# Pair 0's two layer-norm sums as eight accumulating matmuls each, in place of sums made ready on VectorE and GpSimd

## The chip, the cores and the metric

One Trainium2 chip; the program runs on all 8 cores. Each core has its own 4 of the 32 images and nothing is exchanged between cores. The metric is the device time in microseconds of the slowest core. Engines are called TensorE (PE in the rows), VectorE (DVE), ScalarE (ACT), GpSimd (POOL) and SyncE (SP, which here only issues loads and stores).

## The reference, cut to what matters

```python
h = tok(A_abslog, A_phase, x, 1024)            # 2 Re( C' @ exp(dtA t) ): (32 images, 64 tokens, 1024 features)
h = h + attn(layernorm(h), wq, wk, wv, wo)     # rotary, causal softmax, 32 heads
h = h + ffn(layernorm(h), qweight, lut4, lut8, bias)   # 4-bit codebook weights here

def layernorm(x, eps=1e-5):                    # over the 1024 features, no scale and no shift
    m = mean(x, -1); v = var(x, -1)
    return (x - m) / sqrt(v + eps)
```

The change is in the first `layernorm` alone: in the mean of h and the mean of h squared over the 1024 features of each token.

## The kernel before, in words

**Layout.** A core has 4 images of 64 tokens, 256 tokens. Features lie on the partitions: `resid` is [128 partitions, J = 8 blocks, 256 tokens], 1024 features in all. A sum over the features of a token is therefore a sum over 8 blocks and 128 partitions. TensorE makes the sum over partitions with a 128x128 matrix `ones` that holds 1/1024; the result is the mean, repeated on every partition.

**Mixing.** The first stage makes h with float32 matmuls in four chunks of 16 token positions (`mix`, L460 to L474), each in two parts. VectorE and GpSimd make the operands part by part (L1100 to L1103, L1289 to L1292). ScalarE copies each chunk from PSUM to `resid` (`take_mix`, L750; semaphore `mix_copied`) and writes its squares to `square` (`squared`).

**Pairs.** Two chunks make a pair g: the first 32 positions of each of the 4 images are pair 0, the last 32 pair 1. So one pair is 128 tokens. Pair 0's first norm begins while pair 1 is still being mixed.

**The sums of pair 0.** The mean: VectorE adds the 8 blocks with one reduction (L1106) into `presums[:, 0]`, and TensorE multiplies that by `ones` in one matmul, which stands in the last mixing part ahead of position 12 of 16 (L467, `FIRST_SUMS_AT`). The squares: GpSimd adds the 8 blocks in three steps, 4, 2 and 1 blocks wide (L1294 to L1301), into `presums[:, 1]`; TensorE multiplies that by `ones` behind the mixing (L494). **The sums of pair 1** have no such help: TensorE runs eight matmuls for each, one a block, that accumulate in PSUM (`second_pair_sums`, L481 to L487).

**What waits for the sums.** VectorE copies the mean (L1060, `mean1_ready`), takes the variance (L1067, L1068), and ScalarE its root (L766). GpSimd subtracts the mean from the pair (`centre`, L1327, four parts; it waits for `mean1_ready`), VectorE multiplies by 1/std (`normalise`, L1077), ScalarE writes the f16 high half of the result (L772), VectorE the low half (L1082), and TensorE starts the first product with a pair as soon as its first part is there (L525).

**Each engine works its queue in order.** VectorE, behind the mixing: the reduction of L1106, piece 0's low half (L1024), the exclusive-or of the codebook words (L1091), mean and variance of pair 0, piece 1's low half (L1024), then for both pairs normalising and low halves with pair 1's mean and variance in between, piece 4's low half (L1024), and the rotary steps with the codebook's match planes (L1094) and one-hot rows (L1033). GpSimd: the three additions, centring of pair 0, low halves of pieces 2 and 3 (L1309), centring of pair 1, the low halves of pieces 5 and on. ScalarE: the copies of the chunks, root and high halves of pair 0, high halves of pieces 4 and 5 (L705, L708), root and high halves of pair 1, then pieces 6, 7, ... between the products' rows.

**Weight pieces.** The attention weights come as 32 pieces of 512 KB through 4 stage buffers. A piece is loaded, ScalarE makes its high half, VectorE (pieces 0, 1 and 4) or GpSimd (the others) its low half, and only then SyncE issues the load of the piece four further on (L437 to L439), in order.

The lines of the change and of what calls it:

Of the kernel before, what the change touches and what calls it, by code (L numbers as in the profile page):

```python
# [19 lines left out]
ALU, ACT, AX = mybir.AluOpType, mybir.ActivationFunctionType, mybir.AxisListType  # L20
# [3 lines left out]
IMAGES, T, N, L = 32 // CORES, 64, 64, 1024  # L24
# [3 lines left out]
J = L // P  # L28
# [3 lines left out]
CHUNKS = 4  # L32
# [31 lines left out]
PAIR = 2 * HC  # L64
# [106 lines left out]
def build(nc, a, out):  # L171
    ctx = ExitStack()
    with ctx:
        def sb(name, shape, dt):
            return ctx.enter_context(nc.sbuf_tensor("s_" + name, shape, dt))

        def carver(region, words):
# [18 lines left out]
        resid = sb("resid", [P, J, TOKENS], F32)  # L196
# [3 lines left out]
        ones = sb("ones", [P, P], F32)  # L200
# [46 lines left out]
        cg2 = cg[:, 1]  # L247
        tail = A(F32, 4 * PAIR * IMAGES)
        cg_i = tail.rearrange("p (s t i) -> p s t i", s=2, t=T)
        mean1, presums = (tail[:, k * 2 * PAIR * IMAGES:(k + 1) * 2 * PAIR * IMAGES].rearrange("p (g n) -> p g n", g=2) for k in range(2))  # L250

        var = c_in.rearrange("p s t i -> p (s t i)")[:, 0:TOKENS].rearrange("p (g n) -> p g n", g=2)
        square, centred = (turns_at[:, k * 2 * J * IMAGES * PAIR:(k + 1) * 2 * J * IMAGES * PAIR].rearrange(
            "p (g j i h) -> p g j i h", g=2, j=J, i=IMAGES) for k in range(2))
# [33 lines left out]
        LN1 = [[b[g][:, 0:PAIR * IMAGES] for g in range(2)] for b in (TR, D)]  # L288
# [4 lines left out]
        S = {n: ctx.enter_context(nc.semaphore(n)) for n in (  # L293

            "ab_loaded const_loaded consti_loaded c_loaded words_loaded lut_loaded top_loaded "
            "w_loaded_0 w_loaded_1 w_loaded_2 w_loaded_3 "

            "w_hi w_lo_dve w_lo_pool masks_ready ready_consts "

            "dve_step pool_step u_ready u_abs a_logs logs_ready exped a_turned turned turned_abs sined grown cg_ready "  # L300

            "w1_ready w2_ready first_ready cross_ready table_ready mixed mix_copied squared "

            "presums_ready presum_squares mean_pe sum_pe mean1_ready ln1_step var_ready rstd_ready centred xn_ready "
            "x_hi x_lo x_ordered "

            "prod_pe scaled rotated qk_pe qk_hi qk_lo v_zero v_hi v_lo "
# [67 lines left out]
        def pair_of(v, g):  # L375

            return v.rearrange("p j (i h) -> p j i h", h=T)[:, :, :, g * PAIR:(g + 1) * PAIR]
# [75 lines left out]
        def _(pe):  # L453
# [6 lines left out]
            def mix(part):  # L460
                c, first, stop = MIX_PARTS[part]
                for ready in ("table_ready", "w1_ready", "w2_ready"):
                    pe.wait_ge(S[ready], part + 1)
                if c >= 2 and first == 0:
                    pe.wait_ge(S["mix_copied"], c - 1)
                for h in range(first, stop):
                    if c == CHUNKS - 1 and h == FIRST_SUMS_AT:  # L467
                        first_pair_sum(0)
                    o = MIX[c % 2][h // 8][0:HW, h % 8 * 64:(h % 8 + 1) * 64]
                    tab = table[:, c, h].rearrange("p a b -> p (a b)")  # L470
                    nc.tensor.matmul(o, tab, w1[:, c, h].rearrange("p r i -> p (r i)"), start=True, stop=False)  # L471
                    last = nc.tensor.matmul(o, tab, w2[c][:, h].rearrange("p r i -> p (r i)"), start=False, stop=True)  # L472
                    if h % 8 == 7:
                        last.then_inc(S["mixed"], 1)  # L474

            def first_pair_sum(k):

                pe.wait_ge(S[("presums_ready", "presum_squares")[k]], 1)
                nc.tensor.matmul(LN1[k][0], ones[:, :], presums[:, k], start=True, stop=True).then_inc(S[("mean_pe", "sum_pe")[k]], 1)

            def second_pair_sums():  # L481

                for k, (ready, part, sem) in enumerate((("mix_copied", pair_of(resid, 1), "mean_pe"), ("squared", square[:, 1], "sum_pe"))):
                    pe.wait_ge(S[ready], CHUNKS)
                    for j in range(J):
                        last = nc.tensor.matmul(LN1[k][1], ones[:, :], part[:, j], start=(j == 0), stop=(j == J - 1))
                    last.then_inc(S[sem], 1)  # L487

            pe.wait_ge(S["ready_consts"], 1)
            pe.wait_ge(S["grown"], 1)  # L490
            warm(WARM_UP, SC[1])
            for part in range(len(MIX_PARTS)):
                mix(part)
            first_pair_sum(1)  # L494
            second_pair_sums()

            def codebook_step(d):

# [161 lines left out]
            for k, (summed, ready, sem) in enumerate((("sum1", "h1_ready", "mean2_pe"), ("sum2", "h1_squared", "square2_pe"))):  # L660
                pe.wait_ge(S[summed], J - 3)
                nc.tensor.matmul(TR[k][:, 0:TOKENS], ones[:, :], sum12[:, k * TOKENS:(k + 1) * TOKENS], start=True, stop=False)
                for j in (J - 2, J - 1):
                    pe.wait_ge(S[ready], j + 1)
                    last = nc.tensor.matmul(TR[k][:, 0:TOKENS], ones[:, :], square2[:, j % 2] if k else resid[:, j], start=False, stop=(j == J - 1))
# [244 lines left out]
        def _(dve):  # L910
            V = nc.vector
            st = Step(dve, S["dve_step"])
# [187 lines left out]
            for part in range(1, len(MIX_PARTS)):  # L1100
# [1 line left out]
                input_first(part)  # L1102
                table_sum(part)  # L1103

            dve.wait_ge(S["mix_copied"], 2)
            V.reduce_sum(presums[:, 0].rearrange("p (i h) -> p i h", h=PAIR), pair_of(resid, 0).rearrange("p j i h -> p i h j"),  # L1106
                         AX.X).then_inc(S["presums_ready"], 1)
            for m in PIECES_FRONT[:FRONT_BEFORE_LN1]:
                piece_lo(m)
            match_first()  # L1110
# [159 lines left out]
        def _(pool):  # L1270
            Gp = nc.gpsimd
            st = Step(pool, S["pool_step"])
# [18 lines left out]
                if part >= TABLE_LEAD - 2 and part + 2 < len(MIX_PARTS):  # L1291
                    table_first(part + 2)  # L1292

            pool.wait_ge(S["squared"], 2)  # L1294
            for half in (4, 2, 1):
                dst = square[:, 0, 0:half] if half > 1 else presums[:, 1].rearrange("p (i h) -> p i h", h=PAIR).unsqueeze(1)
                ins = Gp.tensor_tensor(dst, square[:, 0, 0:half], square[:, 0, half:2 * half], ALU.add)
                if half > 1:
                    st.link(ins)
                else:  # L1300
                    ins.then_inc(S["presum_squares"], 1)  # L1301

            def piece_lo(m):
                if m in DVE_PIECES:
                    return
                u, q = m // 4, m % 4
                pool.wait_ge(S["w_hi"], m + 1)
                w = weights[:, u % SLOTS, :, 2 * q:2 * q + 2].rearrange("p s k o -> p s (k o)")
                Gp.tensor_tensor(w[:, 1], stage[:, m % STAGES], w[:, 0], ALU.subtract).then_inc(S["w_lo_pool"], 1)  # L1309
# [116 lines left out]
```

## Time and profile before

| | |
|---|---|
| time, median of 2 runs | 219.71 us (218.31 and 221.12) |
| the profiled execution's own time | 220.11 us |
| its span on the slowest core (core 6) | 218.3 us; the cores 214.2 to 218.3 |
| busy: TensorE / VectorE / ScalarE / GpSimd | 177.0 / 167.5 / 149.4 / 125.4 us |
| the chain that ended last | TensorE 39%, VectorE 21%, ScalarE 21%, GpSimd 8% |

The profile is one execution on the slowest core, with times in us from the span's start. The page cuts the span into 40 equal slices; its row of the granted TensorE clock, in tenths of full speed, reads `9999559999999996999799999999699999999999`, so it dips in slices 5 and 6 and for a moment later. Full speed is 2.4 GHz; the other level is 1.2. A row of a timeline gives start, duration, engine, line and operation, what it writes and reads, how many instructions were merged in it, and in brackets how long the engine stood idle before it and what ended that.

### The profile page before, as it was taken

To read this page: it belongs to the slowest core of one execution; us is meant where nothing else is said; L and a number is where in the kernel's file an instruction comes from. 1 tells how busy PE (TensorE), PEld (TensorE's weight loads), DVE (VectorE), ACT (ScalarE), POOL (GpSimd) and SP (SyncE) were. 2 spreads that over 40 slices of the span, in tenths; PEclk is the share of its full clock that TensorE was granted. 3 is DMA by queue.
4 is the path that set the end of the run, shared out by engine and by line. 5 is a ranking of instruction groups with operands and counts; after the bars stand their busy time and mean duration, and the time that the engine had idled before them with its cause. 6 is when DMAs were issued, how large, how long until landed. Compare 5 with 4: busy or idle time off the path is not lost.

```text
span 218.3 us, 5379 instructions; the slowest of 8 cores (214.2 to 218.3 us)
## 1 busy us (share of the span) xinstructions
PE 177.0 (81%) x2196; PEld 128.1 (59%) x2196; DVE 167.5 (77%) x292; ACT 149.4 (68%) x285; POOL 125.4 (57%) x100
## 2 busy tenths in 40 slices
PE   0025199999998778975999999895899999679995
PEld 0025199983444445542664555454789998568885
DVE  5979999987879999689797485869926664899511
ACT  7699339969886894983687999999714325725600
POOL 0023499499799889383533889898205532890000
PEclk9999559999999996999799999999699999999999
DMA  6999000118366665053115174530000000000221
GB/s 89 326 345 305 16 3 3 53 58 239 107 222 192 192 197 166 29 173 116 53 48 192 63 223 117 182 99 3 3 0 3 5 0 5 0 0 3 66 81 48
DMA packets 6936, 21.97 MB, mean 101 GB/s; under 512 B 896, under 2 KB 2560, under 8 KB 6784
## 3 DMA queue, kind: packets, MB, share of 16 engines
q1 hardware_dynamic: 6912, 21.63, 31.7%
q8 instruction: 17, 0.28, 0.5%
q14 instruction: 7, 0.06, 0.1%
HBM read 20.58 MB, written 1.05 MB: 99 GB/s over the span
## 4 chain that ended last, share of the span: by engine, by line
PE 39%; DVE 21%; ACT 21%; POOL 8%; issue 8%; DMA 2%; ACTq 0%; DVEq 0%
PE bank L611 10%; PE bank L677 7%; ACT s_stage L708 6%; PE bank L530 6%; ACT s_weights L705 6%; PE bank L509 5%; POOL s_weights L1309 4%; PE bank L471 4%; PE bank L472 4%; DVE s_wf_region L1048 3%; POOL s_work L1327 3%; DVE s_words L1033 2%; ACT s_wf_region L778 2%; DVE s_words L1094 2%; DMA s_stage<-in_w_pieces 2%
## 5 line engine op out<-in xcount | busy, mean ns | idle before, releaser
L1309 POOL TENSOR_TENSOR s_weights<-s_stage,s_weights 128x1024 f16<-128x1024 f32 x29 | 66.8, 2318 | 22.6 <-ACT s_stage L708 22.5
L530 PE MATMUL bank<-s_weights,s_x_t 128*128 128x512 f16 x192 | 49.7, 391 | 0.4 <-DVE s_x_t L1082 0.4
L778 ACT ACTIVATE s_wf_region<-bank 128x256 f16<-128x256 f32 x64 | 22.1, 387 | 17.8 <-PE bank L509 17.8
L705 ACT ACTIVATE s_weights<-s_stage 128x1024 f16<-128x1024 f32 x32 | 33.4, 1053 | 0.6 <-DMA s_stage<-in_w_pieces 0.6
L509 PEld LDWEIGHTS bank<-s_coef,s_words 128*128 128x128 fp8e4 x512 | 22.0, 100 | 18.6 <-DVE s_wf_region L1048 5.3
L708 ACT ACTIVATE s_stage<-s_stage 128x1024 f32<-128x1024 f32 x29 | 30.5, 1053 | 0.0
L509 PE MATMUL bank<-s_coef,s_words 128*128 128x64 f16 x512 | 24.2, 196 | 7.4 <-DVE s_wf_region L1048 6.3
L1048 DVE CAST_PREDICATED s_wf_region<-s_top_mask,bank 128x256 f16<-128x256 uint8 x60 | 22.3, 415 | 8.7 <-ACT s_wf_region L778 8.5
L530 PEld LDWEIGHTS bank<-s_weights,s_x_t 128*128 128x128 f16 x192 | 17.0, 100 | 15.7 <-issue 1.0
L677 PE MATMUL bank<-s_x_t,s_wf_region 128*128 128x256 f16 (+1 forms) x216 | 22.4, 261 | 3.1 <-issue 1.8
L471 PE MATMUL bank<-s_weights,s_wf_region 128*64 128x64 f32 x128 | 17.5, 241 | 6.7 <-DVE s_weights L990 6.7
L530 PE MATMUL bank<-s_weights,s_wf_region 128*128 128x512 f16 x96 | 22.8, 380 | 0.0
L677 PEld LDWEIGHTS bank<-s_x_t,s_wf_region 128*128 128x128 f16 x216 | 18.6, 98 | 5.7 <-issue 1.9
L611 PE MATMUL bank<-s_work,s_weights 128*128 128x256 f16 x192 | 21.9, 273 | 0.0
L611 PEld LDWEIGHTS bank<-s_work,s_weights 128*128 128x128 f16 x192 | 18.4, 98 | 2.2
L457 PE MATMUL bank<-s_ones 128*128 128x128 f32 x36 | 7.1, 344 | 15.3 <-DVE s_work L980 15.3
L471 PEld LDWEIGHTS bank<-s_weights,s_wf_region 128*64 128x64 f32 x128 | 14.3, 156 | 7.0 <-DVE s_wf_region L1005 6.9
L1033 DVE TENSOR_SCALAR s_words<-s_words 128x1024 int32<-128x1024 int32 x16 | 17.3, 1083 | 0.0
L1276 POOL TENSOR_TENSOR s_wf_region<-s_work 128x512 f32<-128x512 f32 x8 | 8.5, 1076 | 14.7 <-DVE s_work L980 14.7
L457 PEld LDWEIGHTS bank<-s_ones 128*128 128x128 f32 x36 | 5.9, 244 | 15.2 <-issue 15.2
L876 ACT ACTIVATE s_work<-s_resid 128x256 f32<-128x256 f32 x8 | 3.3, 417 | 16.2 <-DVE s_resid L1220 16.2
L530 PEld LDWEIGHTS bank<-s_weights,s_wf_region 128*128 128x128 f16 x96 | 8.7, 98 | 8.9
(141 smaller groups left out, 351.7 us busy)
## 6 DMA issues: line engine op xcount, KB each, us to landing
s_stage<-in_w_pieces SPq DMA_DIRECT2D x32, 512.0 KB, 3.8
s_words<-in_plane_words SPq DMA_DIRECT2D x1, 3072.0 KB, 17.5
out_h<-s_resid SPq DMA_DIRECT2D x7, 128.0 KB, 1.7
s_work<-in_c_t SPq DMA_DIRECT2D x1, 256.0 KB, 4.4
s_top_words<-in_top_words SPq DMA_DIRECT2D x1, 128.0 KB, 17.3
out_h<-s_resid SPq DMA_DIRECT2D x2, 64.0 KB, 1.5
s_const<-in_c_float SPq DMA_DIRECT2D x1, 111.0 KB, 4.2
s_work<-in_front SPq DMA_DIRECT2D x1, 82.0 KB, 1.9
```

Of the source, the lines that this page charges most:

```text
L457: nc.tensor.matmul(bank[:, 0:P], ones[:, :], ones[:, :], start=True, stop=True)
L471: nc.tensor.matmul(o, tab, w1[:, c, h].rearrange("p r i -> p (r i)"), start=True, stop=False)
L509: last = nc.tensor.matmul(view[:, g], hot[:, e % HOTS, d % 4 * 8 + g], coef[:, blk * 8 + g], start=True, stop=True)
L530: last = nc.tensor.matmul(G[n % 2][:, :], x[:, tile * P:(tile + 1) * P], weights[:, u % SLOTS, wp, k], start=(k == 0 and m == 0), stop=(k ...
L611: last = nc.tensor.matmul(SC[jo % 2][:, 0:TOKENS], weights[:, u % SLOTS, wp, k, jo % 4 * P:(jo % 4 + 1) * P], o_t[:, xp, k], start=(k == 0 ...
L677: last = nc.tensor.matmul(bank[:, cols], wf[:, wp, k, jo * P:(jo + 1) * P], x_t[:, xp, k, cols], start=(k == 0 and m == 0), stop=(k == J - ...
L705: hi = A_(weights[:, u % SLOTS, 0, 2 * q:2 * q + 2].rearrange("p k o -> p (k o)"), stage[:, m % STAGES], ACT.Copy, scale=WS)
L708: hi = A_(stage[:, m % STAGES], stage[:, m % STAGES], ACT.Copy, scale=WS)
L778: last = A_(wf[:, :, j, blk * P:(blk + 1) * P], low, ACT.Copy)
L1033: V.tensor_scalar(hot_words[:, e % HOTS], words[:, 0, w0:w0 + GROUPS * 16], shift[0], 0x40 * BYTES, shift[1], ALU.bitwise_and).then_inc(S[ ...
L1048: V.copy_predicated(wf[:, :, j, blk * P:(blk + 1) * P], top_bytes[:, j % MASKS, blk * P:(blk + 1) * P].unsqueeze(1).broadcast_to([P, 2, P] ...
L1309: Gp.tensor_tensor(w[:, 1], stage[:, m % STAGES], w[:, 0], ALU.subtract).then_inc(S["w_lo_pool"], 1)
```

## The change

`presums` and its two semaphores go. `first_pair_sum` and `second_pair_sums` become one function `pair_sum(g, k)`, which does for either pair what was done for pair 1: eight accumulating matmuls of `ones` with the 8 blocks of `resid` (k = 0) or of `square` (k = 1), behind a wait for the ScalarE copies or squares of that pair's two chunks. Pair 0's mean stands where its single matmul stood, ahead of position 12 in the last mixing part; its squares, and pair 1's two sums, follow the mixing. VectorE's reduction and GpSimd's three additions are taken out.

```diff
--- before.py
+++ after.py
@@ -247,7 +247,7 @@
         cg2 = cg[:, 1]
         tail = A(F32, 4 * PAIR * IMAGES)
         cg_i = tail.rearrange("p (s t i) -> p s t i", s=2, t=T)
-        mean1, presums = (tail[:, k * 2 * PAIR * IMAGES:(k + 1) * 2 * PAIR * IMAGES].rearrange("p (g n) -> p g n", g=2) for k in range(2))
+        mean1 = tail[:, 0:2 * PAIR * IMAGES].rearrange("p (g n) -> p g n", g=2)
 
         var = c_in.rearrange("p s t i -> p (s t i)")[:, 0:TOKENS].rearrange("p (g n) -> p g n", g=2)
         square, centred = (turns_at[:, k * 2 * J * IMAGES * PAIR:(k + 1) * 2 * J * IMAGES * PAIR].rearrange(
@@ -301,7 +301,7 @@
 
             "w1_ready w2_ready first_ready cross_ready table_ready mixed mix_copied squared "
 
-            "presums_ready presum_squares mean_pe sum_pe mean1_ready ln1_step var_ready rstd_ready centred xn_ready "
+            "mean_pe sum_pe mean1_ready ln1_step var_ready rstd_ready centred xn_ready "
             "x_hi x_lo x_ordered "
 
             "prod_pe scaled rotated qk_pe qk_hi qk_lo v_zero v_hi v_lo "
@@ -465,7 +465,7 @@
                     pe.wait_ge(S["mix_copied"], c - 1)
                 for h in range(first, stop):
                     if c == CHUNKS - 1 and h == FIRST_SUMS_AT:
-                        first_pair_sum(0)
+                        pair_sum(0, 0)
                     o = MIX[c % 2][h // 8][0:HW, h % 8 * 64:(h % 8 + 1) * 64]
                     tab = table[:, c, h].rearrange("p a b -> p (a b)")
                     nc.tensor.matmul(o, tab, w1[:, c, h].rearrange("p r i -> p (r i)"), start=True, stop=False)
@@ -473,26 +473,22 @@
                     if h % 8 == 7:
                         last.then_inc(S["mixed"], 1)
 
-            def first_pair_sum(k):
-
-                pe.wait_ge(S[("presums_ready", "presum_squares")[k]], 1)
-                nc.tensor.matmul(LN1[k][0], ones[:, :], presums[:, k], start=True, stop=True).then_inc(S[("mean_pe", "sum_pe")[k]], 1)
-
-            def second_pair_sums():
-
-                for k, (ready, part, sem) in enumerate((("mix_copied", pair_of(resid, 1), "mean_pe"), ("squared", square[:, 1], "sum_pe"))):
-                    pe.wait_ge(S[ready], CHUNKS)
-                    for j in range(J):
-                        last = nc.tensor.matmul(LN1[k][1], ones[:, :], part[:, j], start=(j == 0), stop=(j == J - 1))
-                    last.then_inc(S[sem], 1)
+            def pair_sum(g, k):
+
+                ready, part, sem = (("mix_copied", pair_of(resid, g), "mean_pe"), ("squared", square[:, g], "sum_pe"))[k]
+                pe.wait_ge(S[ready], 2 * g + 2)
+                for j in range(J):
+                    last = nc.tensor.matmul(LN1[k][g], ones[:, :], part[:, j], start=(j == 0), stop=(j == J - 1))
+                last.then_inc(S[sem], 1)
 
             pe.wait_ge(S["ready_consts"], 1)
             pe.wait_ge(S["grown"], 1)
             warm(WARM_UP, SC[1])
             for part in range(len(MIX_PARTS)):
                 mix(part)
-            first_pair_sum(1)
-            second_pair_sums()
+            pair_sum(0, 1)
+            pair_sum(1, 0)
+            pair_sum(1, 1)
 
             def codebook_step(d):
 
@@ -1102,9 +1098,6 @@
                 input_first(part)
                 table_sum(part)
 
-            dve.wait_ge(S["mix_copied"], 2)
-            V.reduce_sum(presums[:, 0].rearrange("p (i h) -> p i h", h=PAIR), pair_of(resid, 0).rearrange("p j i h -> p i h j"),
-                         AX.X).then_inc(S["presums_ready"], 1)
             for m in PIECES_FRONT[:FRONT_BEFORE_LN1]:
                 piece_lo(m)
             match_first()
@@ -1291,15 +1284,6 @@
                 if part >= TABLE_LEAD - 2 and part + 2 < len(MIX_PARTS):
                     table_first(part + 2)
 
-            pool.wait_ge(S["squared"], 2)
-            for half in (4, 2, 1):
-                dst = square[:, 0, 0:half] if half > 1 else presums[:, 1].rearrange("p (i h) -> p i h", h=PAIR).unsqueeze(1)
-                ins = Gp.tensor_tensor(dst, square[:, 0, 0:half], square[:, 0, half:2 * half], ALU.add)
-                if half > 1:
-                    st.link(ins)
-                else:
-                    ins.then_inc(S["presum_squares"], 1)
-
             def piece_lo(m):
                 if m in DVE_PIECES:
                     return
```

## Rows read from the trace of the kernel before

**Rows 1.** Cores: core, span from first to last instruction, mean granted TensorE clock.

```profile
core 1: 214.2 us, clock 0.976
...
core 2: 216.2 us, clock 0.968
...
core 3: 218.3 us, clock 0.961
...
core 6: 218.3 us, clock 0.953
```

**Rows 2.** Chain of waits, core 6, 43 to 61 us: start, duration, what.

```profile
43.86 2.77 POOL s_work L1327 x4
...
51.80 2.75 POOL s_work L1327 x4
...
57.73 3.28 DMA s_stage<-in_w_pieces
```

**Rows 3.** Chain of waits, core 0, 44 to 51 us.

```profile
44.30 0.43 PE bank L479 x2
...
46.02 1.17 DVE s_weights L1024
...
47.21 3.63 DMA s_stage<-in_w_pieces
```

**Rows 4.** Timeline of TensorE, core 6, 42 to 54 us.

```profile
42.89 0.49 PE L479 MATMUL bank<-s_work,s_ones 128*128 128x128 f32 x2
...
45.31 2.05 PE L486 MATMUL bank<-s_resid,s_ones 128*128 128x128 f32 x16 [0.44 <-ACT s_resid L758]
...
47.20 1.95 PE L486 MATMUL bank<-s_work,s_ones 128*128 128x128 f32 x16
...
48.99 5.35 PE L530 MATMUL bank<-s_weights,s_x_t 128*128 128x512 f16 x24
```

**Rows 5.** Timeline of VectorE, core 6, 38 to 54 us.

```profile
38.68 1.96 DVE L1106 TENSOR_REDUCE s_work<-s_resid 128x128 f32<-128x1024 f32 x1
...
43.49 0.29 DVE L1060 COPY s_work<-bank 128x128 f32<-128x128 f32 x1 [0.50 <-PE bank L479]
...
44.98 0.29 DVE L1067 SCALAR_TENSOR_TENSOR s_work<-bank,s_work 128x128 f32<-128x128 f32 x1 [0.88 <-PE bank L479]
...
46.18 1.53 DVE L1024 SCALAR_TENSOR_TENSOR s_weights<-s_stage,s_weights 128x1024 f16<-128x1024 f32 x1
...
53.38 0.76 DVE L1077 TENSOR_TENSOR bank<-s_work,bank 128x256 f32<-128x256 f32 x2 [1.01 <-ACT bank L766]
```

**Rows 6.** Timeline of GpSimd, core 6, 38 to 47 us.

```profile
38.08 2.63 POOL L1297 TENSOR_TENSOR s_work<-s_work 128x512 f32<-128x512 f32 x3
...
43.86 2.77 POOL L1327 TENSOR_TENSOR s_work<-s_resid,s_work 128x256 f32<-128x256 f32 x4 [3.15 <-DVE s_work L1060]
```

**Rows 7.** Timelines of GpSimd and VectorE, core 1, 54 to 58 us.

```profile
54.07 2.12 POOL L1309 TENSOR_TENSOR s_weights<-s_stage,s_weights 128x1024 f16<-128x1024 f32 x1
...
55.45 1.84 DVE L1024 SCALAR_TENSOR_TENSOR s_weights<-s_stage,s_weights 128x1024 f16<-128x1024 f32 x1
```

**Rows 8.** Timelines: first one-hot rows in cores 1, 2, 6; first values in 2, 6.

```profile
67.71 5.03 DVE L1033 TENSOR_SCALAR s_words<-s_words 128x1024 int32<-128x1024 int32 x2
...
69.80 5.04 DVE L1033 TENSOR_SCALAR s_words<-s_words 128x1024 int32<-128x1024 int32 x2
...
68.63 5.03 DVE L1033 TENSOR_SCALAR s_words<-s_words 128x1024 int32<-128x1024 int32 x2
...
144.31 0.63 PE L594 MATMUL bank<-s_work 128*64 128x64 f16 x24
...
146.61 0.63 PE L594 MATMUL bank<-s_work 128*64 128x64 f16 x24
```

**Rows 9.** Stretches, cores 6 and 2: length, busy by engine, clock, DMA share, GB/s.

```profile
82.00:88.00 6.00, 5.25 (x46) 3.19 (x45) 6.00 (x11) 2.91 (x7) 4.88 (x5) 0.72 0.55 175
...
82.00:88.00 6.00, 4.72 (x58) 2.94 (x59) 6.00 (x10) 4.04 (x9) 5.70 (x5) 1.00 0.57 183
```

## The prediction

> **What bounds the kernel now.** I read the spans of the cores first, then the chain of waits of the slowest core and of one fast core, then the timelines of TensorE, VectorE and GpSimd between 38 and 58 us, and last two landmarks in several cores to see whether a delay at 45 us lives on to the end.
>
> The spans show that the time is that of one core: core 6 with 218.3 us, core 2 with 216.2, core 1 with 214.2 [rows 1]. The chain of core 6 leaves TensorE with the sum for pair 0's mean and goes on through GpSimd's centring of pair 0 at 43.86, its centring of pair 1 at 51.80 and, behind VectorE's low half of weight piece 4, the load of a piece at 57.73 [rows 2]. The chain of core 0 takes another way through the same stretch: the second sum (of squares) at 44.30, VectorE's low half of piece 1, the load that this releases [rows 3], and then ScalarE's root for pair 1. So two ways run side by side: one hangs on the first sum, the other on the second. In core 6 the second way is there too: VectorE's first normalise of pair 1 at 53.38 sat 1.01 us waiting for ScalarE's root [rows 5]. TensorE itself works without a gap until its sums end, but for 0.44 us before pair 1's [rows 4].
>
> Does a delay there reach the end? VectorE's first pair of one-hot rows starts at 67.71 in core 1 and 69.80 in core 2 [rows 8], 2.09 apart; the spans are 2.0 apart [rows 1]. What is late at 68 us is late at the end. The one thing that breaks this is TensorE's clock: from the one-hot rows to the first value matmul core 2 takes 144.31 - 69.80 = 74.5 us, core 6 takes 146.61 - 68.63 = 78.0 [rows 8]; between 82 and 88 us core 6 was granted 0.72 of full speed (a mix of 2.4 and 1.2 GHz), core 2 1.00 [rows 9].
>
> **What is removed.** VectorE's reduction, 1.96 us from 38.68, and GpSimd's three additions, 2.63 us from 38.08 [rows 5, 6]. Neither is waited for: VectorE finds itself 0.50 us early at the mean, and GpSimd sits idle for 3.15 us before its centring [rows 5, 6]. I cost both at nothing. What hides them is TensorE's mixing, which ends later; if that cover were gone, VectorE's would be worth at most its 1.96 us. Behind VectorE's reduction are piece 0's low half and the exclusive-or of the codebook words; they start 1.96 us earlier and end in a longer wait for the same mean. SyncE's next load (piece 4, released by piece 0's low half) is issued as much earlier; its data wait for ScalarE, which comes to it only after pair 0's high halves. Nothing again. The load behind it, piece 5's, waits for piece 1's low half, and that moves with VectorE, below.
>
> **What is added.** Each of the two sums of pair 0 becomes eight float32 matmuls of 128x128 in place of one. Pair 1's sums are just that today: they start at 45.31 and 47.20, and what follows starts at 48.99 [rows 4]. Eight take 47.20 - 45.31 = 1.89 us, or 48.99 - 47.20 = 1.79; one is 0.236 or 0.224. I take 0.236, from the sum that reads the same strided layout; the upper end is the row's whole 2.05 over eight, 0.256. Seven more are 1.65 us (1.57 to 1.79).
>
> The new waits cost nothing: the copies and squares of pair 0 that they ask for were there at 38.68 and 38.08, when VectorE and GpSimd began to read them [rows 5, 6], and TensorE comes to the first sum at 42.89 [rows 4].
>
> Both sums stand in TensorE's queue. The first sits before the last four positions of the mixing, so the mean comes 1.65 us later (VectorE's copy at 43.49 goes to 45.14), and so do the rest of the mixing, ScalarE's last copies and the place where the second sum starts. The second adds its own 1.65: VectorE's variance goes from 44.98 to 48.28, 3.30 late. The 0.44 us gap behind it closes and pair 1's sums come some 2.9 us later; VectorE asks for them only among pair 0's normalising steps, themselves 3.3 late, so they hold up nothing new.
>
> **What then follows on VectorE.** After the variance it makes piece 1's low half, now 46.18 to 47.71, 1.53 us [rows 5]. It would be issued at 49.48. GpSimd by then has shifted by 1.65 only: its centring runs from 45.51 to 48.28 (2.77 long), and then come two weight pieces back to back. What the two engines do to each other is seen in core 1: GpSimd's piece runs from 54.07 to 56.19, VectorE's low half is issued at 55.45 and ends at 57.29 [rows 7], that is 1.10 us after GpSimd's instruction ended. Free of a weight piece it takes 1.17 [rows 3]. So it seems to wait out the running instruction of GpSimd and then to take its own 1.1 us. Here GpSimd's first piece would run from 48.28 to 50.40; VectorE's low half waits 0.92, ends at 51.50 instead of 47.71, and is 3.79 late. The bounds: from no wait at all (1.17, so 0.36 better than now) to a whole piece (2.12 + 1.10 = 3.22, 1.69 worse than now).
>
> The Trainium skill, "SBUF — State Buffer", section "Who interferes with whom", states that a VectorE instruction with two SBUF inputs and a GpSimd instruction that reads SBUF exclude each other and that the second to issue blocks until the first is done. By that rule the sum is 3.8 us; with the low half kept at its present 1.53 it would be 3.3. The 1.84 us in core 1 speak for the rule.
>
> From there all goes through in order: the load of piece 5, its high half on ScalarE, the root for pair 1, normalising, the low half of piece 4, the next load. GpSimd's centring of pair 1 needs pair 1's mean, now late by as much as VectorE, and is done before the later root asks for it.
>
> **Sum.** 1.65 + 1.65 + 0.49 = 3.8 us; with the ends of its terms 2 x 1.57 - 0.36 = 2.8 to 2 x 1.79 + 1.69 = 5.3. The profiled execution took 220.11 us (span 218.3 and 1.8 around it), so it would take 223.9. It stood 0.40 above the median of the two runs, 219.71; as a median I forecast **223.5 us**, 1.7% slower, with a range of its own from 222.3 to 225.
>
> **Rivals.**
> - *The clock spares all cores.* The gaps of TensorE move by nearly 4 us, and no core falls to the lower clock between 82 and 107 us. Then the slowest is core 2's kind: 216.2 + 3.8 + 1.8 = 221.8, or 221.4 as a median. For it: core 2 and core 1 show no such loss. Against: core 6 was not alone in this execution, core 3 ended with it at a clock as low [rows 1]. Chance 0.13.
> - *The clock falls once more, or longer.* The price of core 6's fall is 78.0 - 74.5 = 3.5 us; half of it on top gives 225.2, all of it 227. Chance 0.10.
> - *Only the first sum counts.* If the way over GpSimd is the true one and the second sum has slack in the slowest core, 1.65 us remain: 221.4. Core 6's chain speaks for it, core 0's and the 1.01 us wait for the root against [rows 2, 3, 5]. Chance 0.07.
> - *Not slower: the loads take the delay up.* Between 57.73 and 61 us the chain is the load of a weight piece [rows 2]. If that landing is set by memory and not by its issue, the delay ends there, and the time stays 219.7. It decides at the landing of the piece released by piece 4's low half: unmoved while its issue is 3 us later. Against it: the offsets of cores 1 and 2 survive [rows 1, 8]. Chance 0.06.
> - *The edit frees VectorE where it was needed* and the time falls by more than 2%. The 0.50 us wait at the mean excludes it where it would have to happen. Chance 0.02.
>
> **How the numbers follow.** The forecast has 0.62. The range of 220.9 to 225.3 takes in the forecast nearly whole, the spared clock and the single sum; it leaves out the delay taken up (0.06), the gain (0.02), most of the extra fall (0.07) and some 0.03 of the forecast's upper end. 2% is about what a measurement of this kernel can tell from no change; slower begins at 224.1. About a third of the forecast lies above it (0.20), with the extra fall (0.10): 0.30. Faster by over 2%: 0.02 and a little, 0.03. Within: 0.67.
>
> **What would show it.** In the changed profile the first sum of pair 0 should hold TensorE for about 1.9 us in the middle of the last mixing part; the mean's copy should stand at 45.1, the variance at 48.3, the low half of piece 1 should take about 2.0 us, and the first one-hot rows start 3.8 us later than in the same core before, the end likewise. GpSimd should idle near 7.4 us before centring (3.15 + 2.63 + 1.65). A mean at 45.1 with one-hot rows unmoved would make the loads rival right; a low half of 1.2 us would strike the 0.5 from the sum; a time under 221 with all these shifts in place would put it on the clock.

## The result, and the profile after

The changed kernel takes 224.99 us (median of 11 executions, 222.52 to 227.15); the kernel before, measured again beside it, 220.72 us (median of 10). The ratio is 1.0196, with a 95% interval of 1.0149 to 1.0243: slower by 4.3 us, at the edge of the 2% that this kernel lets one tell from nothing. Times are medians of all executions, while those in which one die was granted a lower clock are left out of every ratio (where too few are left, none is given); in most experiments below that lower clock was so frequent behind 72 us that the kernel before itself took 223 to 229 us, so the verdicts there rest on a stretch ahead of it.

The profiled execution took 223.7 us. Its cores (span, granted clock) end between 217.8 and 221.9 us, core 4 last:

```profile
core 3: 217.8 us, clock 0.969
core 4: 221.9 us, clock 0.962
```

The page's row of the granted clock of core 4, 40 slices, shows no dip between slice 6 and slice 29:

```profile
PEclk9999559999999999999999999999589999999999
```

TensorE's timeline in core 4 (start, duration, line, operation, how many records, idle time before) answers to [rows 4]. In place of one matmul, the first sum now holds TensorE for eight, and so does the second; pair 1's sums follow without the old gap, and the product waits for VectorE instead:

```profile
43.55 2.05 PE L481 MATMUL bank<-s_resid,s_ones 128*128 128x128 f32 x16
46.61 2.05 PE L481 MATMUL bank<-s_work,s_ones 128*128 128x128 f32 x16
48.50 1.95 PE L481 MATMUL bank<-s_resid,s_ones 128*128 128x128 f32 x16
50.28 1.95 PE L481 MATMUL bank<-s_work,s_ones 128*128 128x128 f32 x16
...
53.30 5.35 PE L526 MATMUL bank<-s_weights,s_x_t 128*128 128x512 f16 x24 [1.07 <-DVE s_x_t L1078]
```

VectorE's timeline in the same core answers to [rows 5]. The freed time stands as idle time ahead of the mean (3.94 us) and the variance (2.44 us); the low half of piece 1 takes 2.07 us; the root for pair 1 is waited for 2.33 us where it was 1.01:

```profile
45.71 0.29 DVE L1056 COPY s_work<-bank 128x128 f32<-128x128 f32 x1 [3.94 <-PE bank L481]
48.77 0.29 DVE L1063 SCALAR_TENSOR_TENSOR s_work<-bank,s_work 128x128 f32<-128x128 f32 x1 [2.44 <-PE bank L481]
49.96 2.07 DVE L1020 SCALAR_TENSOR_TENSOR s_weights<-s_stage,s_weights 128x1024 f16<-128x1024 f32 x1
...
59.01 0.76 DVE L1073 TENSOR_TENSOR bank<-s_work,bank 128x256 f32<-128x256 f32 x2 [2.33 <-ACT bank L762]
```

GpSimd's answers to [rows 6], its idle time before centring pair 0 having grown from 3.15 to 7.28 us; ScalarE now waits 1.21 us for a load ahead of piece 5's high half; and SyncE has issued that load and the next one as a pair, 0.37 us apart (in the kernel before the second followed 2.0 to 2.7 us later, over the cores):

```profile
46.08 2.78 POOL L1311 TENSOR_TENSOR s_work<-s_resid,s_work 128x256 f32<-128x256 f32 x4 [7.28 <-DVE s_work L1056]
48.82 5.20 POOL L1293 TENSOR_TENSOR s_weights<-s_stage,s_weights 128x1024 f16<-128x1024 f32 x2
```

```profile
56.81 1.06 ACT L701 ACTIVATE s_weights<-s_stage 128x1024 f16<-128x1024 f32 x1 [1.21 <-DMA s_stage<-in_w_pieces]
```

```profile
52.06 0.80 SPq L439 DMA_DIRECT2D s_stage<-in_w_pieces  x2
```

The chain of waits of core 4 runs through just these: TensorE's sums, VectorE's low half, the load, ScalarE, the root, normalising.

```profile
49.96 2.08 DVE s_weights L1020
...
52.06 4.73 DMA s_stage<-in_w_pieces
```

The load stands at 4.73 us where core 0 had 3.63 before [rows 3]; over the eight cores its median goes from 3.56 to 4.60 us.

**A ruler for the experiments.** TensorE's first sum of pair 0 starts earlier or later from core to core (41.90 to 43.74 us in the changed kernel's profile), so I count from its start. The variance then stands within 0.02 us in all cores of each profile of the table; VectorE's first one-hot rows still spread over 1.0 us in the kernel before and 2.2 in the changed one, but their median came out within 0.11 us in a second profile. I read landmarks in this stretch from the timelines of all eight cores of each profile; the table has their medians, in us after the first sum's start (the low half's end, and the start of the others).

| kernel | mean copied | variance | piece 1's low half ends | root for pair 1 | first one-hot rows |
|---|---|---|---|---|---|
| before | 0.75 | 2.09 | 4.76 | 10.18 | 26.01 |
| changed | 2.16 | 5.21 | 8.48 | 15.02 | 30.56 |
| changed, second profile | 2.16 | 5.22 | 8.47 | 14.92 | 30.45 |
| mean alone by eight matmuls | 2.16 | 3.66 | 6.38 | 11.76 | 27.30 |
| squares alone by eight matmuls | 0.59 | 3.65 | 6.92 | 13.16 | 28.71 |
| removals alone | 0.59 | 2.09 | 4.81 | 10.45 | 26.08 |
| changed, low half early | 2.16 | 5.22 | - | 12.51 | 28.07 |
| changed, loads apart | 2.16 | 5.21 | 8.47 | 14.00 | 29.75 |
| changed, loads apart and no weight piece on GpSimd there | 2.17 | 5.22 | 7.57 | 12.98 | 28.55 |
| before, low half early | 0.53 | 2.09 | - | 9.39 | 25.61 |

The one-hot rows are 4.55 us later in the changed kernel, and the differences of its rows split that: 3.12 up to the variance, (8.48 - 5.21) - (4.76 - 2.09) = 0.60 in the low half, (15.02 - 8.48) - (10.18 - 4.76) = 1.12 between the low half and the root for pair 1, and -0.29 behind it. The measured 4.3 us, whose interval is 3.3 to 5.4, agree with these 4.55.

### The profile page after: what moved, and what is told of

It reads as the page before. It is cut to its first block, busy times and chain, and to the rows that moved or that the text cites. A ratio compares the mean times of both kernels' runs of the same rounds, so it can differ in the third digit from the quotient of the medians.

```text
span 221.9 us, 5431 instructions; the slowest of 8 cores (217.8 to 221.9 us)
## 1 busy us (share of the span) xinstructions
PE 178.9 (81%) x2224; PEld 129.5 (58%) x2224; DVE 165.1 (74%) x291; ACT 149.4 (67%) x285; POOL 122.2 (55%) x97
## 4 chain that ended last, share of the span: by engine, by line
PE 36%; DVE 25%; ACT 20%; issue 10%; DMA 6%; POOL 2%; DVEq 0%; ACTq 0%
PE bank L607 10%; PE bank L673 7%; ACT s_stage L704 6%; ACT s_weights L701 5%; DVE s_wf_region L1044 5%; DMA s_stage<-in_w_pieces 5%; PE bank L471 4%; PE bank L472 4%; PE bank L505 3%; DVE s_top_mask L1038 3%; PE bank L526 3%; DVE s_words L1029 2%; POOL s_weights L1293 2%; PE bank L481 2%; DVE s_weights L1020 1%
## 5 line engine op out<-in xcount | busy, mean ns | idle before, releaser
L1293 POOL TENSOR_TENSOR s_weights<-s_stage,s_weights 128x1024 f16<-128x1024 f32 x29 | 65.9, 2284 | 23.7 <-ACT s_stage L704 23.6
L526 PE MATMUL bank<-s_weights,s_x_t 128*128 128x512 f16 x192 | 47.7, 379 | 2.8 <-DVE s_x_t L1078 2.8
L505 PEld LDWEIGHTS bank<-s_coef,s_words 128*128 128x128 fp8e4 x512 | 20.7, 98 | 17.7 <-DVE s_words L1029 5.4
L505 PE MATMUL bank<-s_coef,s_words 128*128 128x64 f16 x512 | 23.3, 193 | 6.1 <-DVE s_wf_region L1044 5.0
L526 PEld LDWEIGHTS bank<-s_weights,s_x_t 128*128 128x128 f16 x192 | 16.5, 98 | 17.7 <-DVE s_x_t L1078 3.5
L1029 DVE TENSOR_SCALAR s_words<-s_words 128x1024 int32<-128x1024 int32 x16 | 19.9, 1250 | 0.0
```

The lines of the kernel that those rows point to most:

```text
L505: last = nc.tensor.matmul(view[:, g], hot[:, e % HOTS, d % 4 * 8 + g], coef[:, blk * 8 + g], start=True, stop=True)
L526: last = nc.tensor.matmul(G[n % 2][:, :], x[:, tile * P:(tile + 1) * P], weights[:, u % SLOTS, wp, k], start=(k == 0 and m == 0), stop=(k ...
L1029: V.tensor_scalar(hot_words[:, e % HOTS], words[:, 0, w0:w0 + GROUPS * 16], shift[0], 0x40 * BYTES, shift[1], ALU.bitwise_and).then_inc(S[ ...
```

## The experiments

**The mean alone.** `first_pair_sum(0)` gets the eight matmuls, VectorE's reduction goes; the squares stay as they were.

```diff
+                if k == 0:
+                    pe.wait_ge(S["mix_copied"], 2)
+                    for j in range(J):
+                        last = nc.tensor.matmul(LN1[0][0], ones[:, :], pair_of(resid, 0)[:, j], start=(j == 0), stop=(j == J - 1))
+                    last.then_inc(S["mean_pe"], 1)
+                    return
```

> Only the mean of pair 0 is summed on TensorE in eight matmuls; the squares keep GpSimd's additions and one matmul. Queue theory (each sum costs what its seven extra matmuls take, because everything behind it in TensorE's queue and VectorE's variance move): mean and variance both 1.65 us later, end 1.6 to 2.4 us later than the kernel before, about 222.5. Rival (only the first sum counts): all of the loss is here already, +4. Rival (VectorE's freed 1.96 us help): no loss or a gain.

Mean at 2.16, variance at 3.66 (2.09 before), one-hot rows 1.29 us later. Time 230.06 us beside 228.86 for the kernel before, ratio 1.0069 (1.0043 to 1.0094), which is 1.6 us. In time that is the queue theory's size; on the ruler the root for pair 1 is 1.58 late and the one-hot rows a little less, under the 1.6 that I gave as the least. The rival that puts the whole loss here falls, and so does the one that sees a gain.

**The squares alone.** The same edit for k = 1, GpSimd's additions go, VectorE's reduction stays.

> Only the squares of pair 0 are summed on TensorE in eight matmuls; the mean keeps VectorE's reduction and one matmul. Queue theory: the mean stays where it was (TensorE gives it at the same point of the mixing), the variance is 1.65 us later, the low half of piece 1 then meets GpSimd's weight piece and takes about 2 us, the load behind it meets the next load; end 1.7 to 2.9 us later than the kernel before. Rival (the way over GpSimd's centring sets the end, the second sum has slack): within 0.4 us of the kernel before.

The mean stays at 0.59 to 1.29 over the cores, the variance goes to 3.65, the one-hot rows come 2.70 us later: 1.56 up to the variance, 0.60 in the low half, 0.82 between it and the root, and -0.28 behind. Here are the two effects that follow the second sum, in core 0: the low half of 2.06 us on VectorE, and ScalarE's wait for the load behind it.

```profile
47.70 2.06 DVE L1031 SCALAR_TENSOR_TENSOR s_weights<-s_stage,s_weights 128x1024 f16<-128x1024 f32 x1
```

```profile
54.50 1.06 ACT L712 ACTIVATE s_weights<-s_stage 128x1024 f16<-128x1024 f32 x1 [1.17 <-DMA s_stage<-in_w_pieces]
```

The second sum is the dearer one, and the way over GpSimd's centring does not set the end: with the mean unmoved the rest still comes 2.70 late. The time points the other way (223.97 us beside 228.86, ratio 0.9785, 0.9756 to 0.9813); since the kernel before took 220.7 beside the changed one, 8 us less than here, and this kernel's core 1 ends at 216.8 us with 2.70 us lost ahead, it follows the clock behind 72 us, and I take nothing from it.

**The removals alone.** Reduction and additions go, and each sum keeps one matmul, on block 0.

```diff
-                pe.wait_ge(S[("presums_ready", "presum_squares")[k]], 1)
-                nc.tensor.matmul(LN1[k][0], ones[:, :], presums[:, k], start=True, stop=True).then_inc(...)
+                pe.wait_ge(S[("mix_copied", "squared")[k]], 2)
+                part = (pair_of(resid, 0), square[:, 0])[k]
+                nc.tensor.matmul(LN1[k][0], ones[:, :], part[:, 0], start=True, stop=True).then_inc(...)
```

> VectorE's reduction and GpSimd's three additions are taken out and TensorE keeps one matmul for each sum, which reads block 0 of 8 alone: seven eighths of both sums are left out. Queue theory: both removals were covered by TensorE's mixing, so the time is that of the kernel before within 0.5 us, VectorE waits some 2.5 us at the mean instead of 0.5 and GpSimd 5.8 instead of 3.15. Rival (freeing the two engines is worth something): 1 to 2 us faster.

One-hot rows at 26.08 against 26.01; 229.05 us beside 228.86, ratio 1.0007 (0.9988 to 1.0025). The two engines wait longer, if less than I expected, in core 0 thus:

```profile
42.60 0.29 DVE L1061 COPY s_work<-bank 128x128 f32<-128x128 f32 x1 [1.18 <-PE bank L480]
...
42.97 2.77 POOL L1317 TENSOR_TENSOR s_work<-s_resid,s_work 128x256 f32<-128x256 f32 x4 [4.49 <-DVE s_work L1061]
```

What was freed was worth nothing to the end. It was not quite free of effect: the mean is copied at 0.59 in every core, while before four of the eight had it at 0.89 to 1.16, VectorE being still busy. That lateness never reached the variance, which stands at 2.09 in all of them.

**The changed kernel with piece 1's low half early.**

```diff
-FRONT_BEFORE_LN1 = 1
+FRONT_BEFORE_LN1 = 2
```

> The changed kernel with one step moved on VectorE: the low half of weight piece 1 is made before the mean, in VectorE's wait of almost 4 us there, and no longer between variance and normalising. Queue theory with its two further terms (the low half of 2.07 us, lengthened by GpSimd's weight piece, and the load behind it that runs beside another one): both leave the chain, 2.1 to 3.2 us faster than the changed kernel, so 1 to 2.2 us slower than the kernel before. Rival (the loss is in the sums alone, the low half and the load are hidden): within 0.5 us of the changed kernel, some 4 us slower than before.

One-hot rows at 28.07, 2.49 us earlier than in the changed kernel and 2.06 later than before. The 2.49 are more than the low half's whole 2.07, so the load behind it was in the chain as well. Time 228.74 us beside 228.86, ratio 0.9905 (0.9867 to 0.9943); for the reason given at the squares alone I take nothing from it.

**The loads apart.**

```diff
                 if m >= STAGES:
                     wait_low(sp, m - STAGES)
+                if m == 6:
+                    sp.wait_ge(S["w_loaded_1"], 32)
```

> The changed kernel, but SyncE issues the load of weight piece 6 only when piece 5's has landed; in the changed kernel the two are issued together. From TensorE's first sum to ScalarE's root for pair 1 the kernel before takes 10.2 us, the changed one 15.0 (medians over the cores). Shared-load theory (piece 5's load takes some 1.2 us longer because it shares the way from memory with piece 6's): 13.8 to 14.0 here, first one-hot rows and end about 1 us earlier than in the changed kernel, 3 to 3.5 us slower than before. Rival (the load is long for the traffic of other cores, or ScalarE is late for another reason): 15.0 stays and nothing is gained.

The root for pair 1 comes at 14.00 in place of 15.02. In core 6's chain the load of piece 5 takes 3.86 us; in the changed kernel's core 6, issued together with the next, it took 4.62:

```profile
50.72 3.86 DMA s_stage<-in_w_pieces
```

```profile
52.01 4.62 DMA s_stage<-in_w_pieces
```

So it is long because the loads come together. SyncE works in order, so the edit holds back piece 7's load too, which the changed kernel issues 2 us after piece 5's; with the mean alone the next load also follows 2 us later, and there piece 5's took 3.1 to 4.1 us, as before. But which of the loads make it long is not shown, for the edit held the loads apart in all cores at once. In the changed kernel's core 7 the pair was issued together as well, and the first landed as soon as before:

```profile
51.67 3.63 DMA s_stage<-in_w_pieces
```

In its two profiles five cores have 4.4 to 4.8 us and three 3.2 to 4.2, and in seven of the eight neighbouring pairs (cores 0 and 1, 2 and 3, and so on) the core that issued earlier, each counted from its own start, has the shorter load. A core's own second load is therefore not enough to make the first long; the neighbour's loads may be what does, which no run tried. One-hot rows come 0.81 earlier; 228.61 us beside 228.31, with no ratio.

**And no weight piece on GpSimd there.** In addition, GpSimd makes the low halves of pieces 2 and 3 ahead of `centre(0)`.

```diff
-            for m in PIECES_FRONT[:FRONT_BEFORE_LN1]:
+            for m in PIECES_FRONT:
                 piece_lo(m)
...
             centre(0)
-            for m in PIECES_FRONT[FRONT_BEFORE_LN1:]:
-                piece_lo(m)
             centre(1)
```

> As the kernel with the loads apart, and GpSimd makes the low halves of pieces 2 and 3 in its wait of 7 us before centring pair 0, so that no weight piece runs on it when VectorE makes piece 1's. Waiting theory (VectorE's low half waits out the running GpSimd instruction, which makes 1.2 us into 2.07): the low half takes 1.2 us, the root for pair 1 comes 0.9 us sooner than with the loads apart alone. Rival (2.07 us have another cause): the low half stays near 2 us. Neither theory asks for a gain from GpSimd itself.

Piece 1's low half takes 1.16 us, and the root for pair 1 stands 1.02 sooner, at 12.98. The wait has moved to where it costs less: piece 0's low half now runs beside GpSimd's two pieces (38.06 to 42.29) and takes 4.73 us in core 0 (4.71 to 4.73 in four cores, 2.62 to 2.63 in the other four):

```profile
38.64 4.73 DVE L1022 SCALAR_TENSOR_TENSOR s_weights<-s_stage,s_weights 128x1024 f16<-128x1024 f32 x1
...
48.74 1.16 DVE L1022 SCALAR_TENSOR_TENSOR s_weights<-s_stage,s_weights 128x1024 f16<-128x1024 f32 x1
```

```profile
38.06 4.23 POOL L1295 TENSOR_TENSOR s_weights<-s_stage,s_weights 128x1024 f16<-128x1024 f32 x2
```

Time 231.27 us beside 228.31, ratio 1.0035 (0.993 to 1.0139), which does not tell the two apart.

**Both sums inside the last mixing part.** Is it TensorE's time or the place in its queue?

```diff
-                    if c == CHUNKS - 1 and h == FIRST_SUMS_AT:
-                        pair_sum(0, 0)
+                    if c == CHUNKS - 1 and h in (8, 12):
+                        pair_sum(0, int(h == 12))
...
-            pair_sum(0, 1)
```

> The changed kernel with both eight-matmul sums of pair 0 inside the last mixing part, ahead of positions 8 and 12, and piece 1's low half before the mean. TensorE does just as much as in the changed kernel. Place theory (the sums cost through their place in TensorE's queue, not through TensorE's time as such): mean where it was in the kernel before, variance 1 us later, and from there at most 1 us slower than before, 3 us faster than the changed kernel. Rival (TensorE's 3.1 us more of work are lost wherever they stand, since pair 1's sums and the first product come after them): 2.5 to 3.5 us slower than before.

The first sum starts four positions earlier here, 4 x 0.234 = 0.94 us; counted from the old place, the variance stands at 4.3 in place of 5.2, but the root for pair 1 at 12.6 and the one-hot rows at 28.3, as in the changed kernel with the low half early (12.5, 28.1) and 2.3 us later than before. My place theory falls. ScalarE's timeline in core 0 shows one wait on that way, which the next run takes out: pair 0's root at 48.51 stands in its queue behind the copies of the last half chunk, and these wait 4.38 us for the end of a mixing that now ends 3.7 us later than before, counted from the same place.

```profile
47.17 0.77 ACT L753 ACTIVATE s_resid<-bank 64x256 f32<-64x256 f32 x2 [4.38 <-PE bank L472]
47.97 0.63 ACT L756 ACTIVATE s_work<-s_resid 128x512 f32<-128x512 f32 x1
48.51 0.26 ACT L761 ACTIVATE bank<-s_work 128x128 f32<-128x128 f32 x1
```

Time 229.36 us beside 228.31, with no ratio.

**The root ahead of those copies.**

```diff
                 for half in range(2):
+                    if c == CHUNKS - 1 and half == 1:
+                        deviations(0)
...
             take_mix(3)
-            deviations(0)
```

> As the kernel with both sums in the last mixing part, and ScalarE takes pair 0's root before its copies of the last half chunk, no longer behind them. In the kernel with the sums in the mixing the reciprocal was done 6.4 us after the first sum's start, the root came only at 7.6, behind those copies, which wait for the end of the lengthened mixing. ScalarE's-queue theory: root at 6.6, normalising from 6.9 in place of 7.9, the root for pair 1 at 12.5 to 12.8 in place of 13.5, one-hot rows 0.7 to 1 us earlier than 29.2. Rival (TensorE's end of pair 1's sums already sets the rest): only pair 0 moves, root for pair 1 at 13.5.

Pair 0's root comes at 6.53 and normalising at 6.84 (7.56 and 7.85 before that edit), as forecast; the root for pair 1 comes at 13.93 in the best cores and 15.26 in most, no sooner but later. The rival had the right engine, and I had not priced that the copies now stand behind the root and two steps that belong to it. In core 1 TensorE waits 2.26 us for them before pair 1's sums and then runs them slower, and VectorE waits for the second of them:

```profile
50.07 2.49 PE L481 MATMUL bank<-s_resid,s_ones 128*128 128x128 f32 x16 [2.26 <-ACT s_resid L755]
52.35 3.19 PE L481 MATMUL bank<-s_work,s_ones 128*128 128x128 f32 x16
```

```profile
55.58 0.29 DVE L1063 SCALAR_TENSOR_TENSOR s_work<-bank,s_work 128x128 f32<-128x128 f32 x1 [1.91 <-PE bank L481]
```

```profile
48.00:56.00 8.00, 5.93 (x35) 5.59 (x36) 3.70 (x12) 6.61 (x13) 6.13 (x7) 0.79 0.37 131
```

The last row is that stretch of core 1: granted clock 0.79, between its two levels of 1.2 and 2.4 GHz, with the gap at its start. Core 0 had the same gap of 2.26 us, kept the full clock and ran the two sums in 2.05 and 1.95. So behind pair 0's sums come pair 1's, and behind a repaired place the next one is late. Time 227.91 us beside 223.0, with no ratio.

**The kernel before, with its waits filled.** No part of the change, but a search for a better version.

```diff
-FIRST_SUMS_AT = 12
+FIRST_SUMS_AT = 8
...
                         first_pair_sum(0)
+                        first_pair_sum(1)
...
-            for m in PIECES_FRONT[:FRONT_BEFORE_LN1]:
+            for m in PIECES_FRONT[:2]:
                 piece_lo(m)
-            match_first()
             mean(0)
```

`match_first()` went behind pair 0's low halves, and GpSimd's piece 2 ahead of `centre(0)`.

> No part of the change: the kernel before with the same sums on VectorE and GpSimd, and the waits around them filled. Both single matmuls stand ahead of position 8 in place of 12 and behind the mixing; VectorE makes piece 1's low half before the mean and the exclusive-or of the words only after pair 0's low halves; GpSimd makes piece 2's low half before centring pair 0. Queue theory: variance 1.5 us earlier, low half and its load off the chain, first one-hot rows and end 1 to 2.5 us earlier than in the kernel before, 218 to 219.5. Rival (the products, not the norm, set the end there): no change.

It fell: counted from the old place, one-hot rows at 26.6 (26.0 before); 229.17 us beside 228.31, 1.0016 (0.9976 to 1.0055). GpSimd's piece 2 runs beside VectorE's two low halves, which then take 4.30 us together, and the mean, given on time, is copied late, in core 4:

```profile
40.64 4.30 DVE L1024 SCALAR_TENSOR_TENSOR s_weights<-s_stage,s_weights 128x1024 f16<-128x1024 f32 x2
44.86 0.28 DVE L1060 COPY s_work<-bank 128x128 f32<-128x128 f32 x1
```

**The kernel before, with VectorE's part of that alone.** Only the low half early and `match_first()` behind piece 4's low half.

> No part of the change: the kernel before with two steps of VectorE moved. Piece 1's low half is made before the mean of pair 0, the exclusive-or of the words only behind piece 4's low half; GpSimd keeps its order, so no weight piece runs beside the early low halves. Queue theory: the mean stays (0.6 to 1.1 us after the first sum's start), the root of pair 0 too, normalising starts 1 us earlier (3.7 in place of 4.7 us after the first sum), the root for pair 1 up to 1 us earlier than 10.2, the first one-hot rows 0.3 to 1 us earlier than 26.0, the end likewise. Rival (GpSimd's centring of pair 1 sets that stretch): one-hot rows and end unmoved.

Root for pair 1 at 9.39, one-hot rows at 25.61 in most cores: 0.4 us earlier, the lower end of what was forecast. Time 222.31 beside 223.0, with no ratio; so once more, on another chip:

> The kernel before with piece 1's low half ahead of the mean and the exclusive-or behind piece 4's low half, a second time, on a chip of its own with the kernel before and the changed one beside it. In its first profile the one-hot rows stood at 25.6 us after the first sum in place of 26.0. Queue theory: 25.6 again, and a time 0.3 to 0.6 us below the kernel before, if the clock leaves both alone. Rival (what is gained before 72 us is lost among the products): no difference in time.

25.61 again, but 220.56 us beside 220.3, ratio 1.0045 (0.9998 to 1.0093): not a better kernel. Where it goes is seen between 72 and 100 us, core 2 above and core 6 below:

```profile
72.00:100.00 28.00, 23.21 (x248) 13.38 (x246) 25.35 (x39) 23.14 (x42) 21.70 (x15) 0.94 0.47 152
```

```profile
72.00:100.00 28.00, 22.84 (x259) 12.82 (x257) 27.90 (x46) 23.82 (x44) 21.29 (x15) 1.00 0.45 140
```

Core 6 ends at 214.1 us, core 2, with its clock fallen, at 218.4. The median core gains (214.7 us against 215.2 in the kernel before), but the slowest of the eight is now always one that fell: its mean clock was 0.961 or less in all 12 executions, in the kernel before in 9 of 17. Why more cores fall with this order of work stays open.

**The changed kernel again.**

> The changed kernel a second time, beside the kernel before on the same chip. Queue theory with its terms as measured (two sums at 1.57, the lengthened low half 0.5, the two loads side by side 1.0 to 1.2): first sum to one-hot rows 30.6 us (29.4 to 31.5 over the cores) against 26.0 in the kernel before, and 4 to 4.6 us more in time, 1.8 to 2.1%. Rival (the first profile's load was an accident of that execution): 29.4 in most cores, 3.4 us more.

First sum to one-hot rows 30.45 us (29.36 to 31.74). Five cores have the long load, three do not (29.4): not an accident, and not in every core. The time (233.33 us) is not compared; the four cores that kept their clock end at 217.8 to 220.3 us, as in the first profile.

## Why the prediction was right or wrong

The forecast was 223.5 us, 3.8 us slower; measured are 224.99 and 4.3. The direction and the place hold, and the mechanism but for one step; that the time came so near is partly luck.

- **What is removed, at nothing:** held. The removals alone move the one-hot rows by 0.07 us.
- **What is added, 1.65 for each sum:** each takes seven more matmuls at 0.224, the lower of the two rows I had, so 1.57; mean 0.59 to 2.16, variance 2.09 to 5.21, 3.12 in place of 3.30. A small miss, from the dearer row. (The lower end of the stated range, 222.3, also lies 0.2 below what the sum's own 2.8 us give.)
- **Both sums count:** held. Mean alone 1.29, squares alone 2.70, together 4.55 on the ruler (the two alone give 3.99: with both moved the load's term is larger, and the 0.29 gained behind the root counts once); the rival in which only the first counts falls.
- **The low half, 2.02 us long by the working:** measured 2.05 to 2.07 over the cores, and 1.16 without a weight piece beside it. By the Trainium skill's "SBUF — State Buffer", section "Who interferes with whom", it waits for GpSimd's instruction; these two numbers agree with that.
- **"From there all goes through in order: the load of piece 5, ...":** this step failed. I moved the load with its old length. GpSimd, moved by one sum only, had finished piece 2 by the time VectorE, moved by two sums and a wait, finished piece 1; so SyncE, which works in order, issued the loads of pieces 5 and 6 together, and the first took up to 1.3 us longer (4.82 against 3.49 in core 1), though not in every core. That term, 1.12 us between the low half and the root, was missing, and the loads held apart gave 1.02 of it back; whether its own core's next load or the neighbour's makes it so stays open. What I had priced came to 3.12 + 0.60 = 3.72 measured, against 3.79; the missing term, less 0.29 gained behind it, makes the 4.55.
- **The 4 us late pass on to the end:** held. In core 4 the one-hot rows stand at 75.10 and the first values at 149.60, 74.5 us, what core 2 had before [rows 8]:

```profile
75.10 5.05 DVE L1029 TENSOR_SCALAR s_words<-s_words 128x1024 int32<-128x1024 int32 x2
```

```profile
149.60 0.63 PE L590 MATMUL bank<-s_work 128*64 128x64 f16 x24
```

- **The clock, and luck:** TensorE's clock is not the one thing that breaks this: in the kernel before, core 5 took 76.3 us from its one-hot rows to its first values with the full clock all the way. In the profiled execution no core lost time to it between one-hot rows and values, which was a rival at 0.13. The forecast had kept that loss, 3.5 us in core 6, and added 3.8, which makes a span of 218.3 + 3.8 = 222.1; core 4's 221.9 is near it for another reason. Against core 6 before, its first sum starts 0.7 us later, the stretch to the one-hot rows is 5.8 longer (31.55 after 25.74), the one to the values 3.5 shorter, and the rest 0.6 longer. The loads did not take the delay up; they added to it.

## What to carry to other kernels

The sums that two engines prepared here while TensorE was mixing were free; on TensorE each cost its full 1.57 us, as it stood in the queue that everyone else follows. When two engines are moved by different amounts, look at what they release: loads that used to be issued one after the other may come to be issued together, and the one on the chain may land later. Medians of landmarks inside a stretch that the clock leaves alone repeated within 0.11 us, where the end of the execution could not tell 1 us.

## What the runs showed of the hardware that I had not expected

- Of two 512 KB loads issued together, the first landed after 4.4 to 4.8 us in five of eight cores and after 3.2 to 4.2 in three, in both profiles of the changed kernel; held apart, after 3.1 to 3.9 in all.
- VectorE's low half waited out one weight piece of GpSimd in the changed kernel (2.07 us, the second piece then waited). With no weight piece on GpSimd behind the centring it was piece 0's low half that met the pair, issued 0.6 us after the pair's start in all eight cores: in four it waited out one piece (2.62 to 2.63 us, GpSimd's pair 5.20 to 5.21), in four both (4.71 to 4.73 us, the pair 4.22 to 4.23). What decides between the two is not shown; the place within GpSimd's instruction does not.
- The same gap of 2.26 us in TensorE's work ahead of pair 1's sums was followed in five cores by a granted clock of 0.79 over 48 to 56 us (in core 1 a sum of 3.19 us), and in three by the full clock (in core 0 1.95 us).
